# Weight products that nothing reads, ahead of and between the first blocks of maxima in two attentions of a decoder kernel

## The chip, the core and the metric

The kernel runs on one core of a Trainium2 chip. Time is device time in microseconds, from the start of the program to its end; the times shown are medians of several runs. One further execution was recorded by the hardware profiler, and all rows below are from it.

## What is computed

The reference is a decoder of two layers with a residual stream `x` of 2 x 512 tokens of 128 values. Cut to its calls:

```python
x = x + _L0_attn_ref(_layernorm(x), ...)         # 16 gated heads, then "causal" and "meta" attention of 4 heads each
x = x + _L0_xattn_ref(_layernorm(x), ctx_768, ...)
x = x + _L0_ffn_ref(_layernorm(x), ...)          # 8 routed experts and 2 shared ones
x = x + _L1_attn_ref(_layernorm(x), ...)         # 16 heads, inputs and weights rounded to 8 bits
x = x + _L1_xattn_ref(_layernorm(x), ctx_768, ...)
x = x + _L1_ffn_ref(_layernorm(x), ...)
```

The two attentions that matter here are the first, `_L0_attn_ref`, and the quantised one, `_L1_attn_ref`. Each is, for every head, `softmax(q @ k.T * scale) @ v` over 512 queries and 512 keys, for two batches.

## The kernel before

Both attentions are made by one class, `Attention` (line 266). Its work is cut into jobs: a job is a batch and two or four heads. For each job it does these steps, which the text names by a letter, the job and a number:

- **A**, a block of maxima. Two pairs of banks of PSUM go round among A, M, T and the projections. TensorE makes scores of 128 queries for two heads, one 512-column product into each of two banks (line 467), and VectorE takes the maxima of the 128x1024 scores, negated (line 536). A job of two heads has four blocks, one of four heads eight.
- **M**: when a job's last maximum is there, TensorE turns the maxima (line 473), ScalarE and VectorE split them in two parts (lines 591 and 543), and SyncE stores them into extra rows of the queries by DMA (line 615), so that the second product of scores comes with the maximum taken off.
- **B**, a unit: 128 keys by 512 queries of one head (line 486), and ScalarE's exponential of it (line 583).
- **V**: the values, products of the exponentials with `v` for all heads of a job and 128 keys (line 500), into bank 7 (`O_BANK`); **E** copies the result out, **T** turns and divides it (line 510).

The order of all steps is one list, `self.order`, written out by `_schedule` (line 349) before anything runs. Every engine goes through that list and takes its own part of each step, so the list is TensorE's queue in its order: nothing on TensorE overtakes. In both attentions jobs 0 and 1 have two heads. The list of the first attention begins with P0 to P3 (projections for the first gated heads), Q0 to Q3 and L0 to L3 (their DMAs and splits, on other engines), and goes on

```
A0,0 A0,1 A0,2 A0,3 A1,0 M0 A1,1 A1,2 A1,3 B0,0 A2,0 M1 B0,1 B0,2 P4 A2,1 B0,3 A2,2 B0,4 Q4
A2,3 B0,5 V0,0 B0,6 R4 P5 A2,4 B0,7 V0,1 A2,5 ...
```

The list of the quantised attention is the same from A0,0 on, without the P, Q and R. A step A waits for the maximum (or the reader) that used its pair of banks before; P4 is read by ScalarE twice (lines 714 and 715) before its banks are free.

`keep_busy(K, bank, count)` (line 884) makes `count` products of one 128x128 weight matrix with another into the last 128 columns of a bank; nothing reads them. Each is two instructions in the trace, since the data are 32 bits wide. The kernel already uses it in some places, among them through steps of kind `K` in the list, which `_keep_busy` (line 404) puts ahead of steps A: `first` products before the first A, `each` before later ones until the first V.

Before the quantised attention, `quantised_attention` (line 2207) makes projections into banks 2 to 7, finds their ranges (`Spread`, line 2177; TensorE's part at lines 2191 and 2193), and scales them on ScalarE (line 2296: two halves of q, one of k, two of v) and VectorE. The first block waits for the first rounded strips of q and k (semaphore `first_strip`) and for `q_scaled`.

Of the kernel before, what the change touches and what calls it, by code (L numbers as in the profile page):

```python
# [41 lines left out]
class Sems:  # L42


    def __init__(self, nc, ctx):
        self.nc, self.ctx, self.made = nc, ctx, {}
# [219 lines left out]
class Attention:  # L266
# [15 lines left out]
    lead_growth = 0  # L282
# [149 lines left out]
    def extra_tensor(self, pe, step):  # L432
        pass
# [182 lines left out]

class Stacks:


# [247 lines left out]
def attention_buffers(sb, tag, where):  # L869

    return (sb("probs_" + tag, [P, Attention.P_SLOTS, 512], F32, where), sb("osb_" + tag, [P, 2, 512], F32, where),
            sb("negmax_" + tag, [P, 5, TPB * 4], F32, where))
# [11 lines left out]
def keep_busy(K, bank, count):  # L884

    for _ in range(count):
        K.nc.tensor.matmul(K.ps[:, bank, 3 * P:4 * P], K.squares[:, 0, :], K.squares[:, 1, :], start=True, stop=True,
                           skip_group_check=True)
# [24 lines left out]
def decoder_kernel(nc, A, out):  # L913
    ctx = ExitStack()
    with ctx:
# [67 lines left out]
        with ExitStack() as st:  # L983
            packed = [(squares_sb, "squares"), (columns_sb, "columns"), (rows_sb, "rows"), (modulation, "modulation"),
                      (context_sb, "context_weights"), (y_ft, "ctx_768"), (routing_b, "L0_ffn_routing_bias"),
                      (W["L0_ffn_centroids"], "L0_ffn_centroids"), (W["L1_ffn_Wg"], "L1_ffn_Wg"),
                      (qkv_w, "L1_attn_qkv_w"), (proj_w, "L1_attn_proj_w")]
            gated_attention(K, sb, st, A, W, col, row, packed, tok_a, ft_a, w_ident, x_loaded, w_loaded, gated_tiles, wide,
                            wfc, wproj, ffn0_loaded)
# [15 lines left out]
        with ExitStack() as st:  # L1005
            quantised_attention(K, sb, st, row, Q, tok_a, ft_a, nc, quant_tiles)
# [14 lines left out]
class GatedAttention(Attention):  # L1021

    lead_growth = 4
# [48 lines left out]
    def extra_tensor(self, pe, step):  # L1072
        K, nc, ps, bank = self.K, self.K.nc, self.K.ps, self.bank_of.get(step)
        kind, b, i = step
        if kind == "P":
            if b >= self.stk_prologue:
                self.slot_free(pe, step)
            if b == self.stk_prologue:
                pe.wait_ge(*self.late_loaded)
            if b == 7:  # L1080
                self.ln.wait_half(pe, 1)
            if self.stk.items[b].get("meta") is not None:
                pe.wait_ge(self.c_ready, self.stk.items[b]["meta"] + 1)
            self.stk.pe_project(pe, b)
        if kind == "X":
            if bank is not None:
                self.slot_free(pe, step)
            self.wide.tensor(pe, b, i, self.own_bank.get(i, bank))
        if kind not in "CD":
            return  # L1090
        half = slice(b * S, (b + 1) * S)
        self.slot_free(pe, step)
        if i == 0 or (kind, i) == ("C", 2):
            self.last_turned(pe, b, kind == "D")
            src = self.tok_b if i == 0 else self.tok_a
            for t in range(TPB):
                last = nc.tensor.transpose(ps[:, bank, t * P:(t + 1) * P], src[:, b * TPB + t, :], K.ident[:, :])
        elif i == 1:
            pe.wait_ge(*self.read((kind, b, 0)))
            w = self.W["L0_attn_ca_Wout" if kind == "C" else "L0_attn_mc_Wout"]  # L1100
            last = nc.tensor.matmul(ps[:, bank, :], w[:, :], self.ft_a[:, half], start=True, stop=True)
        else:
            pe.wait_ge(self.c_ready, NB + b + 1)
            for t in range(TPB):
                last = nc.tensor.matmul(ps[:, bank, t * P:(t + 1) * P],
                                        self.ft_a[:, b * S + t * P:b * S + (t + 1) * P],
                                        self.W["L0_attn_Wo"][:, :], start=True, stop=True, skip_group_check=True)
        last.then_inc(self.mix_ready, 1)
# [76 lines left out]
def gated_attention(K, sb, st, A, W, col, row, packed, tok_a, ft_a, w_ident, x_loaded, w_loaded, gated_tiles, wide, wfc, wproj,  # L1185
# [64 lines left out]
    jobs = []  # L1250
# [12 lines left out]
    extras = {}  # L1263
# [12 lines left out]
    prologue = [("P", n, 0) for n in range(PROLOGUE)]  # L1276
# [12 lines left out]
    extras["after", ("T", len(jobs) - 1, 0)] = [("X", 0, X.LOW), ("X", 0, X.RAW)]  # L1289
    extras["end"].append(("X", 0, X.FIRST))  # L1290
    prologue += [(kind, n, 0) for kind in "QL" for n in range(PROLOGUE)]
    bufs = (*attention_buffers(sb, "0", st), tok_a, tok_b, ft_a, c_ft)
    att = GatedAttention(K, stk, PROLOGUE, bufs, jobs, 2, prologue, extras, (held,), W, col, row, wide)

# [875 lines left out]

class QuantAttention(Attention):


    lead_growth = 4


class Spread:
# [29 lines left out]
def quantised_attention(K, sb, st, row, Q, tok_a, ft_a, nc, tiles_of_region):  # L2207

    T = NB * S
    q, k, t, ints, x_scaled, xq, w_high, w_low, w_v, o_ints = tiles_of_region  # L2210
# [6 lines left out]
    n = {x: K.sem("q1_" + x) for x in ("x_scale", "x_quant", "w_high", "w_low", "w_v", "q_done", "k_done", "v_done",  # L2217
                                       "reduced", "ranges", "q_scaled", "k_scaled", "v_scaled", "k_first", "q_ints0", "k_ints0", "q_ints1", "k_ints1",
                                       "v_ints", "v_ready", "first_strip", "strips", "score_scale", "o_scaled",
                                       "o_ints", "o_turned", "o_out0", "o_out1", "bias_added", "y_done", "added")}  # L2220
# [7 lines left out]
    jobs = []  # L2228
# [7 lines left out]
    jobs[0].after_b = [(n["k_first"], 1), (n["k_scaled"], 1), (n["v_scaled"], 2)]  # L2236
    for b in range(NB):
        jobs[5 * b].after_v = [(n["v_ready"], b + 1)]
    att = QuantAttention(K, "attq", jobs, 2, 8, *attention_buffers(sb, "q", st), evacuate_on_vector=True,
                         busy=(0, 0, 1))  # L2240

    def strip_of(ops, which, g, b):

# [727 lines left out]
```

## Time and profile before

| | |
|---|---|
| median of 3 runs | 687.2 us (686.75 to 687.46) |
| profiled execution | 685.16 us, its span 683.4 us |
| mean granted clock of TensorE | 0.924 |
| TensorE busy | 580.7 us (85%) |
| VectorE busy | 418.8 us (61%) |
| ScalarE busy | 383.9 us (56%) |
| GpSimd busy | 94.7 us (14%) |

A granted clock of 1.0 is 2.4 GHz and 0.5 is 1.2 GHz; a value between them is a stretch that holds some of each. Busy time of TensorE counts an instruction from its start to its modelled end, so that overlapping products share it. In lists by time a row has its start, its length, engine, line, operation, tiles and the count of instructions merged into it; a bracket at its end is the idle time of the engine ahead of it and what ended that.

### The profile page before, as it was taken

To read this page: it belongs to the slowest core of one execution; us is meant where nothing else is said; L and a number is where in the kernel's file an instruction comes from. 1 tells how busy PE (TensorE), PEld (TensorE's weight loads), DVE (VectorE), ACT (ScalarE), POOL (GpSimd) and SP (SyncE) were. 2 spreads that over 40 slices of the span, in tenths; PEclk is the share of its full clock that TensorE was granted. 3 is DMA by queue.
4 is the path that set the end of the run, shared out by engine and by line. 5 is a ranking of instruction groups with operands and counts; after the bars stand their busy time and mean duration, and the time that the engine had idled before them with its cause. 6 is when DMAs were issued, how large, how long until landed. Compare 5 with 4: busy or idle time off the path is not lost. (4 is left out here: it accounts for less than half of the span.)

```text
span 683.4 us, 9372 instructions
## 1 busy us (share of the span) xinstructions
PE 580.7 (85%) x3281; PEld 316.6 (46%) x3281; DVE 418.8 (61%) x859; ACT 383.9 (56%) x684; POOL 94.7 (14%) x99
## 2 busy tenths in 40 slices
PE   2379899988999687999999997478988766998997
PEld 1112233322343444889998994211222234645876
DVE  8268577577741553635663335887999346746674
ACT  2246866667667247657655441245989723685631
POOL 8200200100000001700000000299000003000000
PEclk9759999999999998999999996568999979997999
DMA  5324210444070700200000000000000001000000
GB/s 159 92 35 60 67 28 2 62 63 64 2 290 23 89 1 20 102 0 2 0 1 1 14 2 1 0 0 2 2 1 2 1 0 71 27 4 1 1 17 15
DMA packets 14785, 22.68 MB, mean 33 GB/s; under 512 B 3524, under 2 KB 9908, under 8 KB 14356
## 3 DMA queue, kind: packets, MB, share of 16 engines
q1 hardware_dynamic: 12916, 15.54, 11.5%
q10 hardware_dynamic: 1824, 6.55, 2.5%
q8 instruction: 26, 0.43, 0.3%
q14 instruction: 19, 0.16, 0.1%
HBM read 9.99 MB, written 0.52 MB: 15 GB/s over the span
## 5 line engine op out<-in xcount | busy, mean ns | idle before, releaser
L536 DVE TENSOR_REDUCE negmax<-ps 128x2 f32<-128x1024 f32 x96 | 113.9, 1221 | 40.9 <-PE ps L467 40.4
L583 ACT ACTIVATE probs<-ps 128x512 f32<-128x512 f32 x192 | 105.9, 598 | 38.6 <-PE ps L486 36.7
L583 ACT ACTIVATE probs_q<-ps,score_scale 128x512 f32<-128x512 f32 x128 | 78.1, 687 | 14.6 <-PE ps L486 13.1
L1858 PEld LDWEIGHTS ps<-experts,hid 128*128 128x128 f32 x640 | 82.6, 191 | 6.9 <-issue 1.0
L1858 PE MATMUL ps<-experts,hid 128*128 128x128 f32 x640 | 84.0, 275 | 0.0
L536 DVE TENSOR_REDUCE negmax_q<-ps 128x2 f32<-128x1024 f32 x64 | 74.8, 1219 | 6.0 <-PE ps L467 5.5
L1935 ACT ACTIVATE hid<-ps 128x512 f32<-128x512 f32 x80 | 47.0, 598 | 47.8 <-PE ps L864 47.8
L864 PE MATMUL ps<-experts,wfc 128*128 128x512 f32 x156 | 49.3, 424 | 0.0
L467 PE MATMUL ps<-gated 64*128 64x512 bf16 x128 | 29.2, 427 | 20.3 <-DMA gated<-parts 9.3
L2029 DVE SCALAR_TENSOR_TENSOR x_tok<-ps,comb,x_tok 128x128 f32<-128x128 f32 x64 | 18.0, 344 | 43.1 <-PE ps L1858 43.1
L500 PE MATMUL ps<-probs_q,v_q 128*32 128x512 f32 x256 | 43.1, 672 | 0.0
L486 PE MATMUL ps<-quantised 32*128 32x512 bf16 x128 | 37.9, 410 | 5.8 <-ACT probs_q L583 3.8
L486 PE MATMUL ps<-gated 64*128 64x512 bf16 x128 | 39.6, 395 | 0.8 <-ACT probs L583 0.8
L467 PE MATMUL ps<-quantised 32*128 32x512 bf16 x128 | 31.3, 437 | 9.8 <-DVE negmax_q L536 5.2
L500 PE MATMUL ps<-probs,gated 128*32 128x512 f32 x256 | 39.1, 612 | 0.0
L2244 POOL TENSOR_SCALAR quantised<-quantised,strip_bounds 128x512 bf16<-128x512 bf16 x14 | 28.8, 2064 | 63.0 <-DVE quantised L2244 62.9
L500 PE MATMUL ps<-probs,v_wide 128*64 128x512 f32 x128 | 33.6, 614 | 0.3
L864 PE MATMUL ps<-silu 128*128 128x512 f32 x108 | 31.5, 428 | 0.3 <-DVE silu L2811 0.3
L758 POOL TENSOR_TENSOR parts<-full,parts 128x512 fp32r<-128x512 f32 x8 | 10.2, 1270 | 155.0 <-ACT parts L715 155.0
L864 PE MATMUL ps<-experts,first_expert 128*128 128x512 f32 x84 | 28.3, 449 | 3.1 <-PEq L1313 3.1
L486 PEld LDWEIGHTS ps<-quantised 32*128 32x128 bf16 x128 | 8.6, 92 | 45.9 <-ACT probs_q L583 34.3
L486 PE MATMUL ps<-q_wide,k_wide 98*128 98x512 f32 x64 | 27.9, 476 | 0.0
(383 smaller groups left out, 920.9 us busy)
## 6 DMA issues: line engine op xcount, KB each, us to landing
q_wide<-parts SPq DMA_DIRECT2D x12, 256.0 KB, 5.7
k_wide<-parts SPq DMA_DIRECT2D x12, 256.0 KB, 7.1
experts<-in_L_ffn_Wfc_dram ACTq DMA_DIRECT2D x1, 2560.0 KB, 9.1
experts<-in_L_ffn_Wproj_dram ACTq DMA_DIRECT2D x1, 2560.0 KB, 15.7
gated<-parts SPq DMA_DIRECT2D x18, 128.0 KB, 2.4
qs_x<-crossing SPq DMA_DIRECT2D x5, 256.0 KB, 3.0
w<-in_L_ffn_W_dram SPq DMA_DIRECT2D x1, 1024.0 KB, 5.5
square_weights<-in_squares_dram SPq DMA_DIRECT2D x1, 768.0 KB, 7.1
```

Source lines behind the costliest of these rows:

```text
L467: last = nc.tensor.matmul(ps[:, bank, at:at + size], rows, keys, start=True, stop=True, skip_group_check=True)
L486: nc.tensor.matmul(ps[0:size, self.B_BANK + g % self.B_SLOTS, :], job.k_at(j, k0, size, 2), job.q_at(j, job.q0, S, 2), start=True, stop=Tr ...
L500: last = nc.tensor.matmul(ps[job.width * j:job.width * (j + 1), self.O_BANK, :], job.v[0:size, job.b, i, job.heads[j], :], self.probs[0:si ...
L536: nc.vector.tensor_reduce(maxima, scores, AX.X, ALU.max, negate=True).then_inc(self.a_max_done, 1)
L583: nc.scalar.activation(self.probs[0:size, g % self.P_SLOTS, :], ps[0:size, self.B_BANK + g % self.B_SLOTS, :], ACT.Exp, scale=scale).then_ ...
L758: ops.tensor_tensor(self._part(n, 1), full, as_f32(self._part(n, 0)), ALU.subtract) \
L864: last = nc.tensor.matmul(out, weights(a), moving(b), start=(start and i == 0), stop=(stop and i == 2), skip_group_check=True)
L1858: last = nc.tensor.matmul(K.ps[:, y_bank(g), i * P:(i + 1) * P], hid[:, m % SLOTS, i * P:(i + 1) * P], wproj[:, FT * e + f, :], start=(f = ...
L1935: nc.scalar.activation(hid[:, m % SLOTS, :], K.ps[:, 2 + m % 4, :], ACT.Gelu).then_inc(n["gelu_done"], 1)
L2029: last = nc.vector.scalar_tensor_tensor(out=K.x_tok[:, t, :], in0=y[:, i, :], scalar=comb[:, t, e:e + 1], in1=K.x_tok[:, t, :], op0=ALU.mu ...
L2244: return ops.tensor_scalar((q, k)[which][:, g, half(b)], ints[:, which, half(b)], Q.low(which, g), Q.high(which, g), ALU.max, ALU.min)
```

## The change

Twenty products are put at the end of the first attention's prologue, into bank 6, and two more behind each of nine blocks of maxima (`RAMP`: blocks 0,2 and 0,3, the four of job 1 and the first three of job 2), into bank 7. In the quantised attention ten products go ahead of the first block, into bank 1, and two behind each of the same nine blocks, into bank 7. There each pair waits first for both scaled halves of v, since bank 7 holds one of these before ScalarE has read it. A step of the new kind `G` has work on TensorE alone.

```diff
+RAMP = [("A", 0, 2), ("A", 0, 3)] + [("A", 1, i) for i in range(4)] + [("A", 2, i) for i in range(3)]
...
 class GatedAttention(Attention):
...
     def extra_tensor(self, pe, step):
         K, nc, ps, bank = self.K, self.K.nc, self.K.ps, self.bank_of.get(step)
         kind, b, i = step
+        if kind == "G":
+            keep_busy(K, i, b)
...
     prologue += [(kind, n, 0) for kind in "QL" for n in range(PROLOGUE)]
+    prologue.append(("G", 20, GatedAttention.FILL_BANK))
+    for step in RAMP:
+        extras["after", step] = [("G", 2, Attention.O_BANK)]
...
 class QuantAttention(Attention):
-
     lead_growth = 4
+
+    def __init__(self, values_read, *given, **named):
+        self.values_read = values_read
+        super().__init__(*given, **named)
+
+    def extra_tensor(self, pe, step):
+
+        if step[0] == "G":
+            pe.wait_ge(*self.values_read)
+            keep_busy(self.K, self.O_BANK, step[1])
...
-    att = QuantAttention(K, "attq", jobs, 2, 8, *attention_buffers(sb, "q", st), evacuate_on_vector=True,
-                         busy=(0, 0, 1))
+    extras = {("after", step): [("G", 2, 0)] for step in RAMP}
+    att = QuantAttention((n["v_scaled"], 2), K, "attq", jobs, 2, 8, *attention_buffers(sb, "q", st), evacuate_on_vector=True,
+                         extras=extras, busy=(10, 0, 1))
```

## Rows read from the trace of the kernel before

**Rows 1.** The page's slices: TensorE's granted clock in tenths, 40 slices.

```profile
PEclk9759999999999998999999996568999979997999
```

**Rows 2.** Stretches: length, busy time (instructions) by engine, granted clock, DMA share, GB/s.

```profile
21.90:26.90 5.00, 0.00 (x0) 0.00 (x0) 0.86 (x4) 1.51 (x3) 3.17 (x3) 1.00 0.47 120
...
31.10:42.90 11.80, 6.90 (x23) 1.26 (x23) 10.57 (x11) 2.44 (x5) 0.00 (x0) 0.50 0.00 1
42.90:50.80 7.90, 7.47 (x17) 1.68 (x18) 3.75 (x4) 4.35 (x8) 1.26 (x1) 0.50 0.44 66
50.80:60.00 9.20, 8.38 (x42) 2.35 (x40) 6.96 (x11) 5.60 (x11) 1.27 (x1) 1.00 0.87 115
439.50:457.00 17.50, 11.95 (x42) 2.33 (x44) 14.58 (x17) 7.21 (x13) 17.27 (x9) 0.50 0.00 0
...
463.80:467.20 3.40, 3.40 (x17) 0.98 (x16) 2.10 (x2) 1.60 (x3) 3.30 (x3) 0.50 0.01 2
```

**Rows 3.** VectorE in order of time, 31 to 60 us: maxima of the first attention.

```profile
31.80 5.75 DVE L536 TENSOR_REDUCE negmax<-ps 128x2 f32<-128x1024 f32 x5 [9.04 <-PE ps L467]
...
38.27 4.62 DVE L536 TENSOR_REDUCE negmax<-ps 128x2 f32<-128x1024 f32 x4 [0.53 <-PE ps L467]
...
45.60 1.23 DVE L536 TENSOR_REDUCE negmax<-ps 128x2 f32<-128x1024 f32 x1 [2.53 <-PE ps L467]
...
51.98 1.23 DVE L536 TENSOR_REDUCE negmax<-ps 128x2 f32<-128x1024 f32 x1 [2.59 <-PE ps L467]
```

**Rows 4.** TensorE in order of time, 31 to 52 us: blocks, P4, first values.

```profile
31.16 1.04 PE L467 MATMUL ps<-gated 64*128 64x512 bf16 x4 [9.32 <-DMA gated<-parts]
...
42.94 2.08 PE L823 MATMUL ps<-h_ft,square_weights 128*128 128x512 f32 x2
44.95 0.61 PE L467 MATMUL ps<-gated 64*128 64x512 bf16 x2
...
47.85 1.92 PE L500 MATMUL ps<-probs,gated 128*32 128x512 f32 x4
...
51.54 0.39 PE L467 MATMUL ps<-gated 64*128 64x512 bf16 x2
```

**Rows 5.** TensorE in order of time, later, at a clock of 1.0: like products.

```profile
52.08 1.05 PE L500 MATMUL ps<-probs,gated 128*32 128x512 f32 x4
...
238.99 1.02 PE L1477 MATMUL ps<-h_ft,square_weights 128*128 128x512 f32 x2
```

**Rows 6.** TensorE in order of time: `keep_busy` where the kernel has it already.

```profile
559.88 2.93 PE L887 MATMUL ps<-square_weights 128*128 128x128 f32 x12
...
566.94 1.58 PE L887 MATMUL ps<-square_weights 128*128 128x128 f32 x12 [1.11 <-PEq L2247]
```

**Rows 7.** Stretches, columns as in rows 2, around the first of these runs.

```profile
559.40:562.80 3.40, 3.40 (x16) 3.23 (x17) 2.56 (x11) 0.00 (x0) 0.00 (x0) 0.50 0.00 0
562.80:566.20 3.40, 3.00 (x27) 2.47 (x24) 1.99 (x4) 0.58 (x1) 0.00 (x0) 1.00 0.00 0
```

**Rows 8.** TensorE in order of time, 434 to 442 us: the quantised attention's start.

```profile
435.18 0.59 PE L2193 MATMUL ps<-tops,ones_rows 6*128 6x6 f32 x2 [0.62 <-DVE tops L2201]
439.59 1.03 PE L467 MATMUL ps<-quantised 32*128 32x512 bf16 x4 [3.82 <-DVE quantised L2244]
441.52 0.61 PE L467 MATMUL ps<-quantised 32*128 32x512 bf16 x2 [0.90 <-DVE negmax_q L536]
```

**Rows 9.** ScalarE in order of time: the scalings of q, k and v.

```profile
437.22 3.45 ACT L2296 ACTIVATE quantised<-ps,plus_round,qkv_range 128x512 f32<-128x512 f32 x5 [14.19 <-DVE qkv_range L2132]
```

**Rows 10.** VectorE in order of time, 446 to 467 us: maxima of the quantised attention.

```profile
446.70 4.62 DVE L536 TENSOR_REDUCE negmax_q<-ps 128x2 f32<-128x1024 f32 x4 [0.53 <-PE ps L467]
...
452.02 3.49 DVE L536 TENSOR_REDUCE negmax_q<-ps 128x2 f32<-128x1024 f32 x3 [0.52 <-PE ps L467]
...
456.80 1.23 DVE L536 TENSOR_REDUCE negmax_q<-ps 128x2 f32<-128x1024 f32 x1 [1.29 <-PE ps L467]
...
466.33 1.23 DVE L536 TENSOR_REDUCE negmax_q<-ps 128x2 f32<-128x1024 f32 x1 [1.20 <-PE ps L467]
```

## The prediction

> **What bounds the kernel now.** I read the clock line of the page first [rows 1]: of 40 slices of 17.1 us only a few stand below 9, and two valleys are long, the second and third slice (17 to 51 us of the span) and the 25th to 28th (410 to 478 us). They hold the starts of the first and of the quantised attention. Then the table by stage [rows 2], where the reader should look at three columns of each row: PE busy, DVE busy, clock. From 21.9 to 26.9 us TensorE does nothing and still has the full clock; at 31.1 it is at half, which is the 1.2 GHz level, and it stays there until 50.8, though it is at work in 6.90 of 11.8 us and then in 7.47 of 7.9. From 50.8 it is at 2.4 GHz. In the quantised attention the half level lasts from 439.5 to 457.0, with 11.95 of 17.5 us of TensorE at work. So a start of an attention, where one block of two score products follows each maximum, does not lift the clock here; some 20 us pass before values and projections do.
>
> What that costs is read from VectorE, which takes the maxima one after another at 1.15 to 1.23 us each and stands idle only where a block isn't there [rows 3]: the bracket of each row gives the idle time ahead of it, 0.53, 2.53 and 2.59 us, each ended by the score products of line 467. The list of TensorE [rows 4] shows why: block 1,1 is issued only when maximum 1,0 has freed its banks, the transposition M0 having the other two; the block 2,1 behind the projection P4 of 2.08 us; the block 2,4 behind the first values (1.92 us), a score unit and the projection P5. All of these are TensorE times at half clock. At full clock the same things take 0.39 us for a block's pair instead of 0.61 [rows 4], 1.05 us for the values instead of 1.92, and 1.02 us for two passes of 128x512 instead of 2.08 [rows 4, 5].
>
> **Part 1: 20 products ahead of the first blocks.** They come after P3 on TensorE's queue. The first block starts at 31.16 after 9.32 us of idle time that a DMA ended [rows 4], so the queue is empty from 21.84. The price of such a product is in the trace already: twelve instructions (six products) took 1.58 us at full clock and 2.93 at half [rows 6], 0.26 and 0.49 us a product. Twenty take 5.3 us and end at 27.1; the block's DMA covers them with 4.0 us to spare, so I cost them at nothing. If that cover were gone they would cost up to 5.3 us. Nobody else waits on that queue: ScalarE's and GpSimd's splits and SyncE's loads need P0 to P3 alone. Whether the clock outlives the remaining 4.0 us of idle time no row settles: it had outlived 5.0 us of nothing and was gone after 9.3 [rows 2, 4]. Bounds: nothing gained, or 0.5 us (0.22 for the first block and as much at the first transposition). I take nothing, the lower bound, since it costs least to be wrong about.
>
> **Part 2: nine pairs of products in the first attention,** behind blocks 0,2 to 2,2. A pair is 0.5 us at full clock and 1.0 at half. The trace shows what a dense run of exactly these products does: from 559.4 to 562.8 TensorE was at half clock and full of work, twelve of these instructions and little else, and it came out at 2.4 GHz [rows 6, 7]; that run had begun 2.9 us before. With a pair behind each block, the half-clock queue from block 0,2 on (33.0, the end of maximum 0,0 [rows 3]) is two score products (0.43 us of issue) and a pair (0.9 to 1.0), that is 1.3 to 1.4 us for each 1.15 us of maximum: full of work without a gap. I therefore place the rise three to five us after 33, at 37 (bounds 36 and 40), against 50.8 before.
>
> Until then the queue falls behind: three blocks by 0.15 to 0.25 us, the transposition M0 by some 0.4 us. Maxima in hand cover nearly all of it; I take 0.2 us of loss.
>
> After that, by hand with full-clock durations:
> - Block 1,1 is issued when maximum 1,0 ends (37.55) and is ready 0.22 us sooner than before: the idle 0.53 becomes 0.31.
> - Blocks 1,2 to 2,0 are ahead of their maxima; their pairs (0.5 us) fit in the 0.8 us that each maximum leaves.
> - P4 starts at 42.7 and is out of the way at 43.6 instead of 44.95 [rows 4]. Block 2,1 then starts its maximum at 44.0 instead of 45.60. This is 1.06 from P4, 0.22 from its own pair, the rest from the earlier bullets. Its filler pair lies in the time in which block 2,2 waits for ScalarE to read P4 (until 45.15): free.
> - Block 2,2's pair is the one on the path: 0.5 us, ahead of B0,4, block 2,3, B0,5, the values, B0,6 and P5. At full clock these end at 48.45; maximum 2,3 ends at 48.0. So block 2,4's maximum starts at 48.9 instead of 51.98, idle 0.9 instead of 2.59.
>
> Sum: 51.98 - 48.9 = 3.1, less part of the early loss that may not be absorbed: **3.0 us**. Bounds 2.3 (rise at 40) and 3.5 (clock full from 31 on). Behind 51.54 both kernels run at full clock in the same order, and the DMAs of the inputs are over (DMA share 0.00 in 31.1 to 42.9 [rows 2]), so the whole pipeline moves by this amount. Late next is TensorE itself, which is at work for 8.38 of 9.2 us from there [rows 2].
>
> **Part 3: ten products and nine pairs in the quantised attention.** The ten come behind the spread of the ranges, which ends at 435.77 [rows 8], at half clock: ten at 0.49 are 4.9 us, at 0.26 they are 2.6, so they end between 438.4 and 440.7, and the first block, ready to go at 439.59 [rows 8], starts up to 1.1 us late. The run at 559.9 came out at full clock after 2.9 us [rows 6, 7]; by that nearest row I take an end near 439.9 and 0.3 us of delay, with the clock full by then. Behind the first block wait VectorE's maxima only.
>
> The added wait, for both scaled halves of V, stands ahead of each pair and so ahead of block 0,3: ScalarE's five scalings end at 440.67 [rows 9], and the block 0,2 before it went at 441.5 in any case. It costs nothing; if ScalarE were later, block 0,3 and all maxima after it would be too.
>
> Gain: VectorE's idle times 0.53 and 0.52 shrink by 0.2 each and the 1.29 us ahead of maximum 2,4 nearly vanishes, since the values behind which that block queues take 1.05 instead of 1.92 and the units 0.2 less each [rows 10]: 1.6 to 1.7 less 0.3, **1.4 us**. Bounds 0.3 and 1.8. VectorE is at work for 14.58 of 17.5 us here [rows 2]: more isn't to be had. The maxima stay the bound until 534, so the gain is carried on.
>
> A term that no edit names: between 463.8 and 467.2 the clock is at half again [rows 2] and the maximum at 466.33 waits 1.20 us [rows 10]. Everything arrives some 4 us earlier, and whether such a later fall comes, and on which products, may differ. I put it at nothing, with 1.5 us to either side.
>
> **Sum.** 3.0 + 1.4 = 4.4 us. The profiled execution took 685.16 us (span 683.4 and 1.8 around it): 680.8 of its own kind. The median of the three runs, 687.2, is 2.0 above it, and measured times are of that kind: **682.8**.
>
> A rule of the Trainium skill speaks against the change: "TensorE: Matmul & The Clock Gate", Part 3, The mechanism, says that matmuls start and end strictly in program order, so a filler can never be stepped over by the work behind it. The trace agrees where it can be seen: block 2,1 starts at 44.95, when P4's 2.08 us from 42.94 are nearly out [rows 4]. Were every filler on the path for that reason, the sum would be the second slow case below; TensorE's idle time makes it 0.5 us.
>
> **The rivals.**
> - *Only the first attention gains.* The ten products end late (1.1 us), VectorE is the bound anyway, and a later fall of the clock gives the rest back. For it: 14.58 of 17.5. Against: the 1.29 us of idle time is plainly behind half-clock values. 687.2 - 3.0 = 684.2, or up to 686 with a late rise. Chance 0.20.
> - *No change.* The clock rises, but only near 45 us and near 452, for the pairs leave it too little work in the stretches where blocks wait for maxima. Gains of 1 us in all: 686.2 to 687.5. Against it: the queue is full at half clock. Chance 0.10.
> - *Slower: the fillers run at half clock to their end.* Place: TensorE's queue at blocks 0,2 to 2,2. Nine pairs add 9 x 0.98 = 8.8 us to 14.4 us of work in the 19.7 us from 31.1 to 50.8: 23.2, 3.5 us over. In 439.5 to 457.0 they add 8.8 to 11.95: 20.8, 3.3 over, and the ten products 1.1 more. 687.2 + 7.9 = 695. It decides at the point where the clock hasn't risen by block 2,0; against it stands the run at 559.9 [rows 6, 7]. Chance 0.07.
> - *Slower: full clock, all pairs on the path.* 18 x 0.5 + 0.3 = 9.3 us against gains of some 5.2 without them: 691. Against it: 4.9 us of TensorE's 11.8 are idle at half clock already [rows 2]. Chance 0.03.
>
> **How the numbers follow.** Forecast 0.60, at 680.3 to 685 by its bounds. A measurement of this kernel tells 0.2%, 1.4 us, from no change, so faster is below 685.8: the forecast's 0.60 and nine tenths of the first rival, 0.78. Within: 0.12. Slower: 0.10. The range runs from 680.0 (3.5 + 1.8 + 1.5, rounded) to 686.8, which takes in the first rival and most of the second.
>
> **What would show it.** Right: the granted clock at 1.0 from about 37 us and from about 440; 40 filler instructions between 21.8 and 27.1; maximum 2,4 near 49 and VectorE's idle time ahead of it under 1.2 us; in the quantised attention no idle time over 0.5 us before the first values. Wrong: half clock past 43 us; fillers of 0.24 us each among the blocks of job 2; the first block of the quantised attention over a microsecond behind the last strip it reads; a longer wait for ScalarE ahead of the pairs; or a gain at 52 us that is gone by 230, which no step above allows.

## The result, and the profile after

The changed kernel takes 694.2 us (median of 7 runs, 689.8 to 702.2) against 687.2 for the kernel before (7 runs beside it, 685.8 to 696.8): ratio 1.009, 95% interval 1.005 to 1.013. Slower, outside the range of the prediction. The profiled execution of the changed kernel took 702.0 us, span 700.2.

Of the kernel before and of several others some runs take 10 us and more longer at a lower mean clock; the ratios leave out those over 1.5% above their kernel's fastest, medians and ranges don't, and the profiled run of the changed kernel is such a run, so that a loss in its trace counts as the change's only where a second trace has it too.

The page's clock line, to be laid beside [rows 1]:

```profile
PEclk9899999999999988999999995577579868997999
```

The first valley (second and third slice) has become a dent; the second, from the 25th slice, is longer than before. Stretches of the changed kernel, columns as in [rows 2]:

```profile
21.50:26.20 4.70, 4.70 (x43) 4.51 (x41) 0.90 (x5) 1.76 (x3) 2.57 (x3) 1.00 0.52 135
31.10:37.00 5.90, 5.00 (x19) 2.35 (x17) 4.78 (x5) 0.00 (x0) 0.00 (x0) 0.51 0.01 3
37.00:42.90 5.90, 5.34 (x33) 3.04 (x33) 5.59 (x6) 2.39 (x4) 0.00 (x0) 1.00 0.01 2
42.90:50.80 7.90, 7.40 (x33) 2.53 (x33) 4.88 (x6) 5.65 (x10) 1.26 (x1) 1.00 0.52 76
...
443.00:446.50 3.50, 2.29 (x15) 0.98 (x15) 2.85 (x3) 2.17 (x4) 3.50 (x2) 0.98 0.02 5
446.50:463.70 17.20, 17.16 (x60) 8.35 (x60) 12.05 (x12) 4.41 (x8) 16.92 (x10) 0.50 0.00 0
463.70:480.00 16.30, 13.78 (x81) 3.31 (x79) 15.05 (x17) 11.62 (x19) 16.20 (x9) 1.00 0.01 2
480.00:515.00 35.00, 34.76 (x152) 6.45 (x150) 22.76 (x27) 19.89 (x35) 2.81 (x2) 0.51 0.01 1
```

In the first attention the clock rises at 37.0, 14 us sooner than before. In the quantised attention it is full for 3.5 us, then at half for 17 us in which TensorE's records are full (17.16 of 17.20), and for another 35 us in the loop behind (34.76 of 35.00), where VectorE has only 22.76 us to do.

**The first attention.** VectorE in order of time, beside [rows 3]:

```profile
36.94 1.23 DVE L536 TENSOR_REDUCE negmax<-ps 128x2 f32<-128x1024 f32 x1 [0.47 <-PE ps L467]
...
38.65 4.62 DVE L536 TENSOR_REDUCE negmax<-ps 128x2 f32<-128x1024 f32 x4 [0.31 <-PE ps L467]
...
44.82 1.23 DVE L536 TENSOR_REDUCE negmax<-ps 128x2 f32<-128x1024 f32 x1 [1.36 <-PE ps L467]
...
50.10 1.23 DVE L536 TENSOR_REDUCE negmax<-ps 128x2 f32<-128x1024 f32 x1 [1.46 <-PE ps L467]
```

The idle times 0.53, 2.53 and 2.59 became 0.31, 1.36 and 1.46; the 0.47 ahead of maximum 1,0 is new. Maximum 2,4 starts 1.9 us sooner (50.10 for 51.98), 0.2 of which the first block had already. TensorE, beside [rows 4] (L890 is the line of `keep_busy`):

```profile
21.57 4.63 PE L890 MATMUL ps<-square_weights 128*128 128x128 f32 x40
30.98 1.03 PE L467 MATMUL ps<-gated 64*128 64x512 bf16 x4 [4.77 <-issue]
32.91 0.60 PE L467 MATMUL ps<-gated 64*128 64x512 bf16 x2 [0.90 <-DVE negmax L536]
33.44 1.22 PE L890 MATMUL ps<-square_weights 128*128 128x128 f32 x4
34.59 0.61 PE L467 MATMUL ps<-gated 64*128 64x512 bf16 x2
...
43.33 1.13 PE L826 MATMUL ps<-h_ft,square_weights 128*128 128x512 f32 x2 [0.45 <-DVE negmax L536]
```

The 20 products are over at 26.2, 4.8 us ahead of the first block, which is still at half clock (1.03 us). A block and its pair take 1.68 us there (32.91 to 34.59). P4 takes 1.13 us instead of 2.08.

**The quantised attention.** TensorE, beside [rows 8], then VectorE, beside [rows 10]:

```profile
438.19 0.59 PE L2210 MATMUL ps<-tops,ones_rows 6*128 6x6 f32 x2 [0.63 <-DVE tops L2218]
438.71 4.58 PE L890 MATMUL ps<-square_weights 128*128 128x128 f32 x20
443.22 0.60 PE L467 MATMUL ps<-quantised 32*128 32x512 bf16 x4
...
447.44 0.61 PE L467 MATMUL ps<-quantised 32*128 32x512 bf16 x2
447.98 1.22 PE L890 MATMUL ps<-square_weights 128*128 128x128 f32 x4
...
449.46 0.60 PE L467 MATMUL ps<-quantised 32*128 32x512 bf16 x2
450.00 1.22 PE L890 MATMUL ps<-square_weights 128*128 128x128 f32 x4
451.15 0.61 PE L467 MATMUL ps<-quantised 32*128 32x512 bf16 x2
```

```profile
450.11 1.23 DVE L536 TENSOR_REDUCE negmax_q<-ps 128x2 f32<-128x1024 f32 x1
...
455.61 1.23 DVE L536 TENSOR_REDUCE negmax_q<-ps 128x2 f32<-128x1024 f32 x1 [0.89 <-PE ps L467]
...
457.95 1.23 DVE L536 TENSOR_REDUCE negmax_q<-ps 128x2 f32<-128x1024 f32 x1 [0.41 <-PE ps L467]
...
464.25 4.76 DVE L536 TENSOR_REDUCE negmax_q<-ps 128x2 f32<-128x1024 f32 x4 [0.85 <-PE ps L467]
```

A block and its pair come every 1.69 us (449.46 to 451.15); VectorE, where it doesn't wait, takes a maximum every 1.15 us or so. So VectorE waits ahead of nearly every maximum. The same maxima stood at 446.70, 452.02 and 456.80 before [rows 10]: they are 3.4 us behind at 450.11, 5.9 at 457.95 and 7.5 at 464.25.

**The balance of this trace**, from the starts of the same VectorE instructions in both traces (minus is sooner): -0.2 at the first maximum; -1.9 at maximum 2,4; -0.8 at 226 and +0.2 at the last maximum of the first attention (half clock from 78 to 81 and from 235 to 238 us, which the trace of before lacks); +2.9 at 257 (half clock from 248 to 255); +3.4 at the first maximum of the quantised attention; +7.9 at maximum 2,3; +5.4 at 482; +15.6 at the last maximum; +16.8 at the end. The mechanism forecast for the first attention took place; what came behind it was not forecast, and the prediction named a gain at 52 us that is gone by 230 as a sign of being wrong: 0.8 of the 1.9 us were left at 226, and none at 240.

The step of 10 us between 482 and the last maximum is the loop at half clock. The same stretch in the kernel before, and VectorE in the changed one:

```profile
480.00:515.00 35.00, 30.88 (x214) 7.75 (x216) 32.49 (x37) 30.55 (x54) 0.00 (x0) 1.00 0.01 2
```

```profile
482.84 2.36 DVE L536 TENSOR_REDUCE negmax_q<-ps 128x2 f32<-128x1024 f32 x2 [0.41 <-PE ps L467]
486.63 2.36 DVE L536 TENSOR_REDUCE negmax_q<-ps 128x2 f32<-128x1024 f32 x2 [1.43 <-PE ps L467]
490.02 2.36 DVE L536 TENSOR_REDUCE negmax_q<-ps 128x2 f32<-128x1024 f32 x2 [1.04 <-PE ps L467]
```

Two maxima come every 3.4 to 3.8 us instead of 2.5 or so, and VectorE, otherwise the bound, waits for TensorE each time.

### The profile page after: what moved, and what is told of

Same layout as the page of the kernel before. It is cut to its first block and busy times, and to the rows that moved or that the text cites. A ratio compares the mean times of both kernels' runs of the same rounds, so it can differ in the third digit from the quotient of the medians.

```text
span 700.2 us, 9636 instructions
## 1 busy us (share of the span) xinstructions
PE 616.2 (88%) x3413; PEld 341.1 (49%) x3413; DVE 420.2 (60%) x859; ACT 384.1 (55%) x684; POOL 94.8 (14%) x99
## 3 DMA queue, kind: packets, MB, share of 16 engines
q1 hardware_dynamic: 12916, 15.54, 11.5%
## 5 line engine op out<-in xcount | busy, mean ns | idle before, releaser
L500 PE MATMUL ps<-probs_q,v_q 128*32 128x512 f32 x256 | 49.2, 782 | 0.0
L890 PE MATMUL ps<-square_weights 128*128 128x128 f32 x244 | 45.3, 332 | 1.1 <-PEq L2265 1.1
L486 PE MATMUL ps<-quantised 32*128 32x512 bf16 x128 | 41.1, 461 | 5.3 <-ACT probs_q L583 4.0
L890 PEld LDWEIGHTS ps<-square_weights 128*128 128x128 f32 x244 | 38.9, 233 | 11.3 <-issue 10.6
L467 PE MATMUL ps<-gated 64*128 64x512 bf16 x128 | 28.4, 408 | 13.1 <-issue 4.8
L486 PE MATMUL ps<-gated 64*128 64x512 bf16 x128 | 38.6, 387 | 0.8 <-ACT probs L583 0.8
L467 PE MATMUL ps<-quantised 32*128 32x512 bf16 x128 | 35.2, 470 | 2.8 <-DVE negmax_q L536 2.2
```

The costliest lines, as they stand in the source:

```text
L467: last = nc.tensor.matmul(ps[:, bank, at:at + size], rows, keys, start=True, stop=True, skip_group_check=True)
L486: nc.tensor.matmul(ps[0:size, self.B_BANK + g % self.B_SLOTS, :], job.k_at(j, k0, size, 2), job.q_at(j, job.q0, S, 2), start=True, stop=Tr ...
L500: last = nc.tensor.matmul(ps[job.width * j:job.width * (j + 1), self.O_BANK, :], job.v[0:size, job.b, i, job.heads[j], :], self.probs[0:si ...
```

## The experiments

Three questions: what each part is worth by itself; why the pairs lift the clock in the first attention and not in the quantised one; and whose the later falls are. Behind the range stands the number of runs.

| kernel | median us (range) | before, same series | ratio, 95% interval |
|---|---|---|---|
| first_only | 697.6 (683.8 to 703.2), 12 | 686.0 | 0.999, 0.995 to 1.003 |
| quant_only | 700.4 (698.2 to 702.0), 5 | 686.0 | 1.020, 1.018 to 1.023 |
| ten_only | 688.0 (686.7 to 710.1), 12 | 686.0 | 1.003, 1.002 to 1.005 |
| quant_pairs | 695.8 (690.6 to 697.7), 6 | 686.0 | 1.014, 1.011 to 1.017 |
| quant_fours | 693.2 (692.1 to 696.7), 4 | 686.8 | 1.011, 1.006 to 1.015 |
| pause | 687.2 (682.8 to 701.4), 12 | 686.8 | 1.000, 0.997 to 1.002 |
| loop_half | 691.3 (686.5 to 695.6), 12 | 686.8 | 1.006, 1.002 to 1.009 |
| first_loop_half | 692.4 (683.0 to 697.0), 12 | 686.8 | 1.005, 1.001 to 1.009 |
| late | 688.1 (683.3 to 690.7), 12 | 685.9 | 1.001, 0.998 to 1.004 |
| first_late | 686.8 (683.5 to 689.1), 12 | 685.9 | 1.000, 0.998 to 1.003 |
| after_late | 691.5 (688.6 to 697.5), 6 | 685.9 | 1.009, 1.005 to 1.012 |
| first_late_end | 683.9 (681.4 to 689.8), 12 | 685.9 | 0.9971, 0.9947 to 0.9995 |

first_pairs and first_20 ran once each (700.1 and 699.9 us); only their traces are used. quant_only has no run below 698.2 us.

### The parts of the change, one at a time

The changed kernel without what it adds to the quantised attention is first_only:

```diff
-    extras = {("after", step): [("G", 2, 0)] for step in RAMP}
+    extras = {}
...
-                         extras=extras, busy=(10, 0, 1))
+                         extras=extras, busy=(0, 0, 1))
```

> The change's part in the first attention alone: 20 products ahead of the first block and the nine pairs; the quantised attention as before. Theory A (the loss is made by the pairs of the quantised attention, which ran at half clock there; the first attention keeps the 1.9 us that the changed kernel had gained at the sixth block of job 2): 685.3 us against 687.2, and a clock of 1.0 from 37 to 200 us. Rival B (the first part is no better: by coming earlier it moves later stretches onto a falling clock, as at 77 and 234 us of the changed kernel, where it lost 1.0 and 3.4 us): 688 to 691, with new stretches at half clock between 60 and 260 us.

Without what it adds to the first attention, quant_only:

```diff
-    prologue.append(("G", 20, GatedAttention.FILL_BANK))
-    for step in RAMP:
-        extras["after", step] = [("G", 2, Attention.O_BANK)]
```

> The change's part in the quantised attention alone: ten products and the nine pairs with their wait; the first attention as before. Theory A: maxima 0,2 to 2,2 fall behind as in the changed kernel (4.5 us lost between the first maximum and maximum 2,3), some 2 of it given back by a full clock right after: 690 to 693. Rival B (the loss is made by later falls of the clock alone): 687 +-2, and another loss than 4.5 us at maximum 2,3.

From quant_only the second part splits further. ten_only, without the pairs, and quant_pairs, without the ten:

```diff
-    extras = {("after", step): [("G", 2, 0)] for step in RAMP}
+    extras = {}
```

```diff
-                         extras=extras, busy=(10, 0, 1))
+                         extras=extras, busy=(0, 0, 1))
```

> Of the change only the ten products ahead of the quantised attention's first block. Theory A (ten products run at half clock for 4.5 us, push the first block 0.5 us late, and the clock they lift is lost again as soon as blocks alone follow): 687.7, the first maximum 0.5 us late, half clock again by 447 us. Rival B (a full clock at the first block is worth its price): 686.5 or less.

> Of the change only the nine pairs in the quantised attention, without the ten products ahead. Theory A (a pair and a block at half clock need 1.7 us of TensorE for 1.15 us of maximum, so 0.5 us is lost for each block until the clock rises): 690 to 692, VectorE idle by 0.4 to 0.9 us ahead of each maximum from 1,1 to 2,3. Rival B (pairs lift the clock within four blocks, as in the first attention): 686 to 687, full clock from about 446 us.

By the ratio the first part alone can't be told from no change (0.999), but that leaves out seven of its twelve runs, at 697.0 us and above; of the 23 runs of the kernel before in that series two took over 696 us (696.8 and 699.7), a split that chance alone gives about three times in a thousand. The theory's 685.3 us fits the other five alone (683.8 to 689.0). The slowdown that the ratios show belongs to the quantised attention, most of it to the pairs; quant_only (forecast 690 to 693) and quant_pairs (690 to 692) came out longer than their theories, and the trace of quant_only has the loop at half clock from 481 to 515 us like the changed kernel's, so its 1.020 is not the price of its products alone.

In the traces, counted from the first maximum of the same attention: the first part gains 1.9 us by maximum 2,4 in first_only, whose traced run took 683.9 us, and 1.3 us are left at its end. The pairs lose 4.5 us from the first maximum to maximum 2,3 in quant_only and 5.3 in quant_pairs; some 2.4 of the 4.5 come back by 482 in quant_only, nothing in quant_pairs. The ten products hold up the first block of the quantised attention:

```profile
435.75 4.64 PE L890 MATMUL ps<-square_weights 128*128 128x128 f32 x20
440.32 1.03 PE L467 MATMUL ps<-quantised 32*128 32x512 bf16 x4
```

TensorE of ten_only: all ten at half clock, 0.46 us each, and the block behind them 0.7 us late by the distance from the spread (435.23 to 440.32, where before had 435.18 to 439.59 [rows 8]). It is at half clock too. The time of ten_only, 688.0, is what its theory said (687.7).

Of the first part, the pairs without the 20 products, and the 20 without the pairs:

```diff
-    prologue.append(("G", 20, GatedAttention.FILL_BANK))
```

```diff
-    for step in RAMP:
-        extras["after", step] = [("G", 2, Attention.O_BANK)]
```

> Of the first part only the nine pairs, without the 20 products ahead of them. The prediction put the 20 at nothing and the gain (3.0 us at max 2,4) on the pairs. By it the clock rises near 37 to 40 us and max 2,4 comes 1.9 to 2.6 us earlier than before, as with both. Rival: without the 20, TensorE has had too little to do by 37 us, the clock rises one step later (40 to 41 us), the cold pairs cost more of the early maxima, and no more than 1 us is gained by max 2,4.

> Of the first part only the 20 products, without the pairs. The prediction put them at nothing: the clock falls at 30 us and stays at half up to about 50 us as before, and no maximum moves by more than 0.3 us up to max 2,4. Rival: the 20 carry the clock through the first blocks by themselves: 1 us or more gained by max 2,4.

Stretches of first_pairs (the two lines above the dots) and of first_20 (the two below):

```profile
31.10:38.70 7.60, 6.70 (x27) 3.88 (x25) 6.57 (x7) 1.10 (x2) 0.00 (x0) 0.51 0.00 0
38.70:50.80 12.10, 11.65 (x60) 4.64 (x59) 9.08 (x9) 7.41 (x14) 1.42 (x2) 1.00 0.39 56
```

```profile
31.10:38.70 7.60, 3.48 (x15) 0.62 (x13) 7.08 (x8) 1.54 (x2) 0.00 (x0) 0.50 0.02 4
38.70:50.80 12.10, 10.95 (x31) 2.17 (x33) 7.29 (x8) 5.91 (x11) 1.26 (x1) 0.59 0.37 53
```

With the pairs alone the clock rises at 38.6 and maximum 2,4 gains 1.4 us from the first maximum; with the 20 alone it rises at 48.5, and the gain is 0.5 us, near the scatter: in seven traces whose first attention is that of before, the same distance differs by -0.3 to 0.5 us. So, by one trace each, the pairs do it and the 20 do nothing that shows, as forecast.

### Why the pairs don't lift the clock in the quantised attention

A block of the first attention works 64 rows of the array (64*128 in [rows 4]), one of the quantised attention 32 (32*128 in [rows 8]), and TensorE's records are full in both. The theory that was put on record takes these rows for the reason, and is tested by whether more products behind each block bring the clock up where two don't. The pairs alone, doubled:

```diff
-    extras = {("after", step): [("G", 2, 0)] for step in RAMP}
+    extras = {("after", step): [("G", 4, 0)] for step in RAMP}
```

> The kernel before with four products instead of two behind each of nine blocks of the quantised attention, and without the ten ahead of them. With two of them behind each block (the pairs alone) the clock stayed at half through the blocks, a block and its pair took 1.69 us where VectorE needs 1.15, and 5.1 us were lost up to max 2,3. Theory: what TensorE did there was too little full-height work for the clock (the blocks use 32 of the 128 rows), so more products lift it. Then the clock is full some 4 us after the first block, a block with four products takes about 0.42 + 4 x 0.21 = 1.3 us at full clock, and the loss up to max 2,3 is the first four blocks at half clock (4 x 1.35 = 5.4 us) and little after: 5 to 7 us. Rival: the products do not lift the clock beside these blocks at all; then every block with its four takes 0.83 + 1.7 = 2.5 us and nine of them lose 9 x 1.35 = 12 us. The total follows by the same numbers: 692 or 698 us.

Stretches of quant_fours, and then one of the changed kernel:

```profile
446.00:449.00 3.00, 3.00 (x14) 2.34 (x14) 2.01 (x2) 0.00 (x0) 3.00 (x2) 0.50 0.00 0
449.00:452.00 3.00, 3.00 (x16) 2.20 (x15) 1.44 (x2) 0.00 (x0) 2.90 (x3) 0.60 0.00 0
452.00:461.00 9.00, 9.00 (x66) 6.34 (x65) 7.24 (x8) 3.15 (x6) 9.00 (x6) 1.00 0.00 1
```

```profile
449.00:461.00 12.00, 11.96 (x43) 6.27 (x41) 8.04 (x9) 3.15 (x6) 12.00 (x7) 0.50 0.00 1
```

With four products a block the clock is up from about 451 on, and stays full until 478; with two it is at half, though TensorE is full of records in both. The loss up to maximum 2,3 is 4.4 us instead of 5.3 for the pairs alone, just under the theory's 5 to 7 and far from the rival's 12. So full records alone did not bring the clock up here: with two products a block it stayed down, with four it came up. That it is the rows of the blocks which make the difference between the two attentions is a guess from the shapes and not shown; blocks of 64 rows were not tried in the quantised attention. Even at full clock a block with four took 1.4 us, 1.6 with a score unit behind it, over VectorE's 1.15; of the numbers tried in these blocks none was free.

The Trainium skill, "TensorE: Matmul & The Clock Gate", Part 1, What's actually happening, says that the clock follows how busy the engine has lately been and is full after sustained work. Read as busy time in the records, this case speaks against it: 11.96 of 12.00 us busy, and half clock.

### Whose the later falls are

The kernel before with VectorE clearing 1536 elements ahead of the ranges of the quantised attention, so that everything behind comes later and TensorE gets no product:

```diff
+            chain(nc.vector.memset(att.probs[:, 0:3, :].rearrange("p a t -> p (a t)"), 0.0))
             ends = spread_qkv.vector(dve, chain).rearrange("p (e a) -> p e a", e=2)
```

> The kernel before with one clearing of 1536 elements by VectorE (some 1.6 us, nothing else) ahead of the spread of the ranges of the quantised attention, so that all behind it begins that much later and TensorE is given no work. Theory (the falls of the clock later in the quantised attention hang on when the work arrives, not on products): the time is not 687 + 1.6 but scatters, with a fall of the clock at another place than 474 to 477 and up to 10 us more or less. Rival (the falls are brought by the products and by the order of the work alone): 688.8 us, the same stretches of half clock as before, each 1.6 us later.

Stretches of pause, and then one of the kernel before:

```profile
248.00:257.00 9.00, 8.54 (x20) 3.36 (x19) 1.08 (x2) 4.75 (x9) 0.00 (x0) 0.50 0.00 1
...
480.00:515.00 35.00, 34.68 (x152) 6.37 (x144) 22.41 (x29) 20.42 (x36) 4.47 (x3) 0.51 0.01 2
```

```profile
248.00:257.00 9.00, 8.50 (x41) 4.02 (x39) 1.75 (x5) 6.49 (x12) 0.00 (x0) 1.00 0.00 1
```

The two costliest falls of the changed kernel are here, without a single added product, and the first of them lies some 180 us ahead of the only edit: 4.4 us were lost in it, 10.2 in the second. So neither needs the change. Ten of the twelve runs lie between 682.8 and 688.2 us and two at 701.4. The rival's 688.8 us with the old stretches is out; the theory's scatter is there, but the long runs come about as often as with the kernel before (7 of 29 runs above 690 in that series), so that the pause brings them is not shown.

That doesn't mean that the change leaves the falls alone. first_only has more runs about 697 us and above than the kernel before, as said. And a short fall between 229 and 240 us stands in all eight traces with products in the first attention, but in two of the eight without; with them, 0.1 to 1.1 us are lost between 226 us and the last maximum of that attention. What decides whether a fall comes stays open.

Can products keep the loop's clock up? One ahead of every second block of the quantised attention, on the kernel before (loop_half) and on first_only (first_loop_half):

```diff
-                keep_busy(K, self.bank_of[step], self.within)
+                keep_busy(K, self.bank_of[step], self.within * (i % 2))
...
-                         busy=(0, 0, 1))
+                         busy=(0, 0, 1), within=1)
```

> The kernel before with one product that nothing reads ahead of every second block of maxima through the whole quantised attention, in the block's own banks. At full clock it takes about 0.21 to 0.26 us of the 0.3 us that TensorE is free in a cycle of 2.48 us (two blocks). Theory (the loop lies near the point at which the clock falls, and full-height work holds it up): no fall of the clock between 465 and 540, the fall at 474 to 477 among them, so about 1.2 us gained there and none of the runs above 690: 684 to 686 us, but up to 1 us lost by the products on the path. Rival (full-height work makes no difference in the loop): the same falls, and at half clock a cycle of 3.79 us grows by 0.43: 688 to 700 us.

> The first part of the change (20 products and nine pairs in the first attention) with one product ahead of every second block of the quantised attention; nothing else in the quantised attention. First part alone: 1.9 to 2.6 us gained by its end, but runs from 684 to 703 us. Theory: the products hold the clock up in the loop, so the runs lie close together at 682 to 685 us. Rival: they do not, and the runs scatter up to 700 us as with the first part alone.

Stretches of loop_half:

```profile
446.50:463.70 17.20, 13.11 (x46) 3.75 (x46) 12.17 (x13) 5.03 (x10) 16.92 (x10) 0.50 0.00 0
463.70:481.00 17.30, 16.77 (x57) 4.09 (x55) 9.03 (x11) 6.18 (x11) 17.20 (x10) 0.53 0.01 1
481.00:515.00 34.00, 31.98 (x223) 10.29 (x222) 31.15 (x36) 28.27 (x49) 2.02 (x1) 1.00 0.01 1
```

Once up, the clock stays full from 481 to 565 us, and a job's eight maxima take 11.5 us (489.1 to 500.6), as the 11.4 of before (488.6 to 500.0): at full clock the products are free, as expected. In pause, at half clock, one such job takes 16.2 us (498.8 to 515.0). But from the first maximum to 482 us this trace loses 8.4 us in blocks at half clock; the trace of first_loop_half, whose clock rises at 464 us, loses 2.1. Both medians missed the theories (684 to 686 and 682 to 685 us). The next two, on the kernel before (late) and on first_only (first_late), leave them out there and begin with job 4, at some 475 us:

```diff
-                keep_busy(K, self.bank_of[step], self.within * (i % 2))
+                keep_busy(K, self.bank_of[step], self.within * (i % 2) * (u > 3))
```

> The kernel before with one product ahead of every second block of maxima of the quantised attention from job 4 on (from about 475 us), none in its first blocks. With such products from the first block on, the clock came up in the loop and stayed (full from 481 to 565 us in the one profile) and eight maxima took 11.5 us as without them, but the blocks between 446 and 481 us lost 9 us at half clock. Theory: from job 4 on the products only hold the clock up, so the runs keep their fast level of 684 to 686 us (the fall at 474 to 477 and those at 542 to 553 may go: up to 1.5 us less) and none goes to 700. Rival: what holds the clock in the loop is not the products; then about one run in four is still above 690 us.

> The first part of the change (20 products and nine pairs in the first attention) with one product ahead of every second block of the quantised attention from job 4 on. Theory: the first part's 1.9 to 2.6 us are kept and the loop stays at full clock: most runs at 682 to 685 us, where the first part alone had six of twelve above 697. Rival: the long stretch at half clock comes all the same, or another fall (before 260 us) takes as much: runs above 690 in the same share as with the first part alone.

All 24 runs lie below 690.7 us, where first_only had seven of twelve at 697.0 and above. For late this says little, since the kernel before, in the same series, had only three of 23 at 699.9 and above. In first_late the loop looks as it should:

```profile
480.00:515.00 35.00, 32.93 (x239) 10.72 (x235) 32.48 (x37) 30.26 (x52) 2.49 (x2) 1.00 0.01 2
```

Behind the first part, then, the long runs are gone with the products in the loop, which fits their being the loop at half clock; no long run of first_only was traced, but the traces of first_pairs and first_20, of 700 us, have the loop at half clock from 475 to 527. But the medians are over the theories' (684 to 686 and 682 to 685 us) and not below that of before: the first part's gain doesn't appear in the time. In first_late's trace 1.3 us are gained by maximum 2,4 and 4.3 are lost at 257 behind a fall at 247 to 258.

The same products on the whole change (after_late, the same two edits) tell what its pairs and its ten products cost without the long stretch. first_late_end is first_late with six products in the idle time ahead of that fall:

```diff
     extras["after", ("M", held + 1, 0)] = [("K", 4, 3)]
+    extras["after", ("A", held + 1, 3)] = [("K", 6, 6)]
```

> The whole change with one product ahead of every second block of the quantised attention from job 4 on, which with the first part alone kept all of twelve runs between 683 and 689 us. It tells apart what the pairs of the quantised attention cost by themselves from what the long half-clock stretch after them (480 to 515 us in the changed kernel) adds. Theory: the products hold the clock in the loop, so that stretch is gone and the runs lie at about 686.8 (first part with the same products) + 0.5 (ten products ahead) + 4 (pairs: 4.5 lost by max 2,3, of which up to 2 come back): 689 to 692 us, none near 702. Rival: the pairs leave the loop in a state in which the products no longer lift the clock; then the median stays at 694 and runs near 702 remain.

> The first part of the change, the products in the loop of the quantised attention from job 4 on, and six products ahead of the last transposition of maxima of the first attention, where TensorE has nothing to do for 1.95 us (244.5 to 246.5 us) and the clock falls right behind in some runs (247 to 258 us, about 4 us lost by 257; unchanged code showed it too). Theory: with those six the clock stays full there; runs fall together at 683 to 685 us, against 683.5 to 689 without them. Rival: the fall has another cause (the later idle of the same stretch or the 0.76 us ahead of it) and comes as before: 683.5 to 689 us, or 1.6 us more if the six are on the path.

after_late has 691.5, in the theory's range, with runs up to 697.5: 4.7 us above first_late, from another series. That is what the quantised attention's ten products and pairs cost with products in the loop, later falls included. Its trace shows once more 4.5 us lost from the first maximum to maximum 2,3, 2.4 of it back by 480. The later half-clock stretch is shorter here (479 to 499) but not excluded by the products. In first_late_end the six lie in the gap and the clock is full behind it (TensorE, then a stretch):

```profile
243.50 1.50 PE L890 MATMUL ps<-square_weights 128*128 128x128 f32 x12
```

```profile
248.00:257.00 9.00, 9.00 (x39) 3.88 (x39) 1.45 (x4) 6.38 (x12) 0.00 (x0) 1.00 0.00 1
```

The gain of 1.7 us at maximum 2,4 is still 1.5 us at the last maximum of the first attention. That the six keep the clock up is not shown by this one trace, since the traces of before and of first_only have no fall there either, without the six and with the same 1.95 us of idle time. At 683.9 against 685.9 us (ratio 0.9971, interval 0.9947 to 0.9995) it is the only version whose interval lies below 1, and barely; it overlaps that of first_late. Eleven of its twelve runs lie below 685.4; the traced one is the twelfth, 689.8, with half clock from 474 to 485 and from 543 to 560.

## Why the prediction was wrong

**Part 1, the 20 products at nothing:** right, the lower bound taken. They end at 26.2 under the cover of the DMA, the clock is at half again by the first block, and alone they move nothing.

**Part 2, the pairs of the first attention, 3.0 us:** the mechanism held to the step. The clock rises at 37.0, forecast 37; the idle times of the three maxima shrink; P4 takes 1.13. The size was off: 1.3 to 1.9 us from the first maximum to maximum 2,4 in seven traces. Three terms were mis-sized. The early loss was put at 0.2 and is 0.8 (from 0.2 sooner to 0.6 later at maximum 1,0): a block and a pair at half clock, put at 1.3 to 1.4 us, took 1.68, and block 1,0 stands behind two of them. Maximum 2,1 was to start at 44.0 and started at 44.82. And the idle time ahead of maximum 2,4, put at 0.9, is 1.46: a pair took 0.7 us there, from its first start to its last end, not 0.5.

**Part 3, 1.4 us gained in the quantised attention:** this is the step that failed, with the wrong sign. It took the clock for full by 440 after the run at 559.9 [rows 6, 7], "by that nearest row". That run is twelve instructions on all 128 rows back to back; behind the ten products come blocks of 32 rows. The ten ran at half clock to their end, the clock came up at 443.05, as the first block was issued, and was at half again from 446.5 with the pairs in place. From there each block and pair took 1.69 us, 0.54 over VectorE's 1.15, and more where a score unit came between: 4.5 us lost by maximum 2,3, in four traces of the pairs behind the ten or alone 4.5 to 5.3. The ten delayed the first block by 0.6 us, not 0.3, and its maximum by 0.4. The added wait cost nothing that the traces show. The slower rival named this mechanism ("the fillers run at half clock to their end") with 3.3 us and 1.1 for the ten, nearly its price, but for both attentions together, with a chance of 0.07. It should have been split. What spoke for a rise, a TensorE "full of work", came true in both attentions, and the clock rose in one; that [rows 8] say 32*128 where [rows 4] say 64*128, and the run at 559.9 128*128, was a difference to be priced.

**The term that no edit names, 0 with 1.5 to either side:** mis-sized. The trace of before did show that the loop can fall to half clock (463.8 to 467.2 [rows 2]); that it can stay there for 35 us, with TensorE as the new bound, it did not show. One such stretch is 10 us, and the fall at 248 up to 4.5. They come without the change too, but runs so long are more frequent with its first part (first_only), and they swallow a gain of 2 us; the prediction's range should have been wider upward for them. (Its low end adds up to 680.4, not to 680.0 or 680.3; nothing hangs on that.)

**Late next:** the prediction carried the first attention's gain to the end of the kernel, "so the whole pipeline moves by this amount". It does only until the clock falls at another place: 1.3 us reach the end in first_only's traced run of 683.9 us, and its median over all runs is 11.6 us above before.

The measured ratio 1.009 stands for 6 us. The traces account for 0.4 (ten, at the first maximum), 4.5 with at most 2.4 back (pairs) and -1.7 (first attention): 0.8 to 3.2 us. The rest, 3 to 5 us, is not accounted for; it would lie in later falls, whose sum differs from run to run. Why the change makes some of them likelier stays open.

## What to carry to other kernels

A TensorE full of work did not tell whether products that nothing reads would lift the clock: between blocks on 64 of the 128 rows two per block did it here, between blocks on 32 rows two didn't and four did, with the records full each time. So price such a change at half clock to its end too, for each stage by itself, and look at the granted clock of that stage. Such products are free only in time in which the engine has nothing to do: six in a gap of 1.95 us and one per two blocks in a loop at full clock cost nothing, while pairs or one per two blocks in a queue at half clock cost 2 to 8 us. And before a gain of 2 us is carried to the end, look in several executions at whether the clock falls somewhere behind it.

## What was not expected of the hardware

- TensorE at half clock with full records, for 34.76 of 35.00 us, in a loop that runs at full clock in other executions: at half clock TensorE is the bound, every gap is filled, and the clock still doesn't come up. It ended at 515 us, in ten_only not before 544. Why it holds on, and why it ends, no run here shows.
- One and the same code, up to 434 us, had half clock from 248 to 258 us in one execution (pause) and full clock in another (the kernel before): 4.4 us from nothing that an edit did. The Trainium skill, "TensorE: Matmul & The Clock Gate", Part 1, What's actually happening, says that the length of the cold phase at a kernel's start differs between runs, and puts the ramp at under 1% of a typical kernel's span. The first agrees: with the first attention unchanged the clock rises between 48.7 and 52.1 us in eight traces. The second speaks of the start and not of falls in a loop, of which one stretch here is 1.5%.
